# Rotary parts with features on partitions, stacked by DMA, in an attention and FFN block on one core

### What does this kernel compute?

```python
B, S, HID = 8, 512, 512
NH, HD, RD = 16, 128, 64          # heads, head width, rotary width
KVC, QC = 128, 384                # latent widths
def rope(t):                      # t1, t2: the halves of the 64 features
    return concat([t1 * cos - t2 * sin, t2 * cos + t1 * sin], -1)
kv_c = h @ W_kvd + b_kvd
q_c  = h @ W_qd + b_qd
q = concat([heads(q_c @ W_qu + b_qu), rope(heads(q_c @ W_qr + b_qr))], -1)
k = concat([heads(kv_c @ W_ku + b_ku), rope(heads(kv_c @ W_kr + b_kr))], -1)
probs = softmax(causal(q @ k.T / sqrt(HD + RD)))
out = (probs @ heads(kv_c @ W_vu + b_vu)) @ W_o + b_o
```

### What does the change do?

The rotary weights are laid out by halves: of each group of four heads, the 4 x 32 first halves of the features are 128 columns, the 4 x 32 second halves another 128. `spin` makes each such half as one PSUM bank of 128 features x 512 tokens (nine matmuls for a query half, three for a key half). VectorE adds the bias and multiplies with cos and sin (two instructions per bank), GpSimd adds or subtracts (`spin_sum`) and takes the low part (`spin_lo`), ScalarE takes the high part (`spun`). Four DMAs a head (`pack`), on the queue of SyncE, then copy 32 partitions of each half from `qr` and `kr` into the rows of `q2` and `kk` (768 KB a head, SBUF to SBUF), once the scores of the head two before are done; a head's first score waits for them. The transposes of `rope`, the bias matmuls and the second copy in `rq` are gone. The score shift of all 16 heads is a product of its own, once a batch (`shift`), transposed in `shiftT`. Two rows of biases are no longer prepared at the start.

```diff
 # TensorE
-            def rotate(g, t, k, new=False):
...
-                    for m in range(NM):
-                        three(ps[:, 0:QW], [qcT[:, hl, m, tok] for hl in (HI, LO)], [wr[:, hl, m, :] for hl in (HI, LO)], m == 0, False)
-                    nc.tensor.matmul(ps[:, 0:QW], selr[:, 0, :], brow[:, g * QW:(g + 1) * QW],
-                                     start=False, stop=True, skip_group_check=True).then_inc(m_full, 1)
...
+            def spin(n, kind, half, new=False):
+                ps = m_bank()
+                cols = slice(half * HF, (half + 1) * HF)
+                if kind == QQ:
...
                     for m in range(NM):
+                        mm = three(ps[:, :], [wr[:, hl, m, cols] for hl in (HI, LO)], [qcT[:, hl, m, :] for hl in (HI, LO)], m == 0, m == NM - 1)
                 else:
...
+                    mm = three(ps[:, :], [wk[:, hl, o:o + HF] for hl in (HI, LO)], [kvT[:, hl, :] for hl in (HI, LO)], True, True)
+                mm.then_inc(m_full, 1)
+            def shift():
+                ps = m_bank()
+                for m in range(NM):
+                    mm = three(ps[0:NH, :], [gsp[:, hl, m, :] for hl in (HI, LO)], [qcT[:, hl, m, :] for hl in (HI, LO)], m == 0, m == NM - 1)
...
-            def rope(j, k):
-                for t in range(NT):
-                    mm = nc.tensor.transpose(ps[:, t * P:(t + 1) * P], rq[:, k, t, j * P:(j + 1) * P], idf)
             def score(j, i, after_y=False):
                 if i == 0:
                     pe.wait_ge(m_free, pl.since(("q", j % 2)))
+                    pe.wait_ge(pack_in[j % 2], 64 * (pl.at("s") // (2 * NT) + 1))
 # TensorE, the order within a group (stage 0, not the first group)
-                    rope(3, 0)
-                    query(2)
-                    rope(3, 1)
+                    query(h0 + 2)
                     project(3)
-                    if not last:
-                        query(3)
+                if not last:
+                    spin(n + 1, KK, 0)
+                    spin(n + 1, KK, 1)
                 context(0)
 # (stage 1)
                 score(2, 1)
                 if not last:
-                    rotate(g + 1, 0, 0)
+                    spin(n + 1, QQ, 0)
                 turn(1, 2)
                 score(2, 2)
                 if not last:
-                    rotate(g + 1, 0, 1)
-                    rotate(g + 1, 1, 0)
+                    spin(n + 1, QQ, 1)
...
+                query(h0 + 3)
                 context(1)
 # (stages 2 and 3)
                 if not last:
-                    query(0)
-                    rope(0, 0)
-                    rope(0, 1)
+                    query(h0 + 4)
...
                 context(2)
                 turn(3, 0)
                 turn(3, 1)
                 if not last:
-                    query(1)
+                    query(h0 + 5)
                     turn(3, 2)
                     score(0, 0)
 # SyncE
+            def pack(n):
+                k, rows = n % 2, slice(n % GH * 32, (n % GH + 1) * 32)
+                sp.wait_ge(rot_lo, 4 * (n // GH + 1))
+                if n >= 2:
+                    sp.wait_ge(s_full, NT * (n - 1))
+                for l in range(2):
+                    to = slice(64 * l, 64 * l + 64)
+                    sp.dma_start(q2[to, k, :].bitcast(F32), qr[rows, l, :, :].bitcast(F32)).then_inc(pack_in[k], 16)
+                    sp.dma_start(kk[to, k, :, :].bitcast(F32).rearrange("p l s -> p (l s)"),
+                                 kr[rows, :, :, :].bitcast(F32).rearrange("p h l s -> p h (l s)")).then_inc(pack_in[k], 16)
 # ScalarE
-            def rope(j, k):
-                hi_of(kk[:, j % 2, HI, :] if k else q2[:, j % 2, :])
+            def spun(n, kind):
+                act.wait_ge(rot_sum, told["unit", kind, n])
+                for k in range(2):
+                    if n:
+                        act.wait_ge(pack_in[k], 128 * n)
+                for half in range(2):
+                    dst = qr[:, HI, half, :] if kind == QQ else kr[:, half, HI, :]
+                    nc.scalar.activation(dst, tmp[:, kind, half, :], ACT.Copy).then_inc(rot_hi, 1)
 # VectorE
-            def rotate(t, k):
...
-            def rope(j, k):
...
+            def spin(n, kind, half):
...
+                nc.vector.scalar_tensor_tensor(out=tmp[:, kind, half, :], in0=src, scalar=b, in1=cost, op0=ALU.add, op1=ALU.mult)
+                nc.vector.scalar_tensor_tensor(out=tmp[:, kind, 3 - half, :], in0=src, scalar=b, in1=sint, op0=ALU.add, op1=ALU.mult).then_inc(m_free, 1)
 # GpSimd
-            def rotate(t, k):
...
+            def spin_sum(n, kind):
...
+                nc.gpsimd.tensor_tensor(t[:, 0, :], t[:, 0, :], t[:, 2, :], ALU.subtract).then_inc(rot_sum, 1)
+                nc.gpsimd.tensor_tensor(t[:, 1, :], t[:, 1, :], t[:, 3, :], ALU.add).then_inc(rot_sum, 1)
+            def spin_lo(n, kind, half):
+                pool.wait_ge(rot_hi, told["unit", kind, n] - 1 + half)
+                dst = [qr[:, hl, half, :] if kind == QQ else kr[:, half, hl, :] for hl in (HI, LO)]
+                nc.gpsimd.tensor_tensor(dst[LO], tmp[:, kind, half, :], dst[HI], ALU.subtract).then_inc(rot_lo, 1)
 # GpSimd, the order within a group
                 normalise(3, 1)
                 if not last:
-                    rotate(3, 1)
+                    spin_lo(n + 1, QQ, 0)
+                    spin_lo(n + 1, QQ, 1)
                 normalise(3, 2)
```

More of the change, by code:

```diff
@@ L31 @@
 HI, LO = 0, 1
+QQ, KK = 0, 1
 class Place:
@@ L48 @@
         "kv_row": dict(m=1),
-        "rotate": dict(m=1, ab=1),
-        "group": dict(grp=1),
+        "spin": dict(m=1),
+        "shift": dict(m=1),
+        "shiftT": dict(m=1),
         "query": dict(m=1, hi=1, qm=1),
-        "rope": dict(m=1, hi=1),
         "score": dict(s=1),
@@ L230, in build @@
         wp_in = [sem(f"wp_in{i}") for i in range(2)]
+        pack_in = [sem(f"pack_in{i}") for i in range(2)]
         wps_out = [sem(f"wps_out{i}") for i in range(2)]
@@ L530, in rotate @@
                 else:
-                    if t == 0 and new:
+                    if new and half == 0:
                         pe.wait_ge(m_free, pl.since(("latent", NM)))
-                    three(ps[:, 0:KW], [kvT[:, hl, tok] for hl in (HI, LO)],
-                          [wk[:, hl, g * KW:(g + 1) * KW] for hl in (HI, LO)], True, False)
-                    nc.tensor.matmul(ps[:, 0:KW], selr[:, 1, :], brow[:, g * KW:(g + 1) * KW],
-                                     start=False, stop=True, skip_group_check=True).then_inc(m_full, 1)
@@ L543, in query, with shiftT @@
                 for m in range(NM):
-                    mm = three(ps[:, :], [wp[:, j % 2, hl, m, :] for hl in (HI, LO)], [qcT[:, hl, m, :] for hl in (HI, LO)], m == 0, m == NM - 1)
+                    mm = three(ps[0:NH, :], [gsp[:, hl, m, :] for hl in (HI, LO)], [qcT[:, hl, m, :] for hl in (HI, LO)], m == 0, m == NM - 1)
+                mm.then_inc(m_full, 1)
+                pl.done("shift")
+                pl.mark("shift", "m")
+            def shiftT():
+                pe.wait_ge(m_free, pl.since("shift"))
+                ps = m_bank()
+                for t in range(NT):
+                    mm = nc.tensor.transpose(ps[:, t * NH:(t + 1) * NH], sh[0:NH, t * P:(t + 1) * P], idf[0:NH, 0:NH])
+                mm.then_inc(m_full, 1)
+                pl.done("shiftT")
@@ L656, in _ @@
             query(1)
-            pe.wait_ge(sel_ready, 1)
-            pe.wait_ge(raw_lo, NJ)
-            pe.wait_ge(brow_in, 3 * 16)
-            for t in range(NT):
-                rotate(0, t, 0)
-                rotate(0, t, 1)
-            pl.done("group")
-            for j in range(2):
-                rope(j, 0)
-                rope(j, 1)
+            pe.wait_ge(g_lo, 1)
+            shift()
+            pe.wait_ge(raw_lo, EARLY + 1)
+            spin(0, KK, 0)
+            spin(0, KK, 1)
+            shiftT()
+            spin(0, QQ, 0)
+            spin(0, QQ, 1)
             pe.wait_ge(bias_ev, 1)
@@ L669, in _, with group @@
                 score(0, i)
-            def group(g, first, last, more):
+            def group(n, first, last, more):
+                h0 = GH * n
                 turn(0, 0)
@@ L694, in group @@
                     project(0)
-                    rope(2, 1)
                     project(1)
@@ L718, in group @@
                 if not last:
-                    rotate(g + 1, 0, 1)
-                    rotate(g + 1, 1, 0)
+                    spin(n + 1, QQ, 1)
                 turn(1, 3)
                 score(2, 3)
-                if not last:
-                    rotate(g + 1, 1, 1)
-                    rotate(g + 1, 2, 0)
-                else:
-                    if more:
-                        pe.wait_ge(ln_xn, pl.at("xn"))
-                        feature(0)
-                        feature(1)
-                    query(3)
+                if last and more:
+                    pe.wait_ge(ln_xn, pl.at("xn"))
```

(234 more changed lines are left out.)

626 lines of the change are left out of this document (262 added, 364 removed).

### What did one profiled run look like?

The page is one execution under the profiler, slowest core; times in us unless marked ns, Lnnn a source line. Parts: engine busy times, 40 slices in busy tenths (PEclk is TensorE's granted clock), DMA queues, the critical chain, the costliest instruction groups (busy, mean ns, idle before and its releaser), DMA issues.

```text
span 2361.3 us, 36698 instructions
## 1 busy us (share of the span) xinstructions
PE 2209.1 (94%) x12834; PEld 1868.1 (79%) x12834; DVE 1641.7 (70%) x5531; ACT 921.0 (39%) x2286; POOL 872.8 (37%) x1174
## 2 busy tenths in 40 slices
PE   5879999999999999999999999999999999899987
PEld 1258888888878888788888887788887888788876
DVE  3348776777776776677867777777767778777763
ACT  2225443344533444244434445244442444344441
POOL 2124343344344332443433442443424434444412
PEclk8889999999999999999999999999999999999997
DMA  8961222422233221322233222332222322332212
GB/s 323 376 199 42 76 77 103 141 93 77 84 128 97 83 77 68 123 97 77 83 119 135 77 77 95 117 104 77 77 100 102 99 93 83 143 90 83 82 60 104
DMA packets 80134, 256.26 MB, mean 109 GB/s; under 512 B 10096, under 2 KB 10256, under 8 KB 77904
## 3 DMA queue, kind: packets, MB, share of 16 engines
q1 hardware_dynamic: 76368, 242.00, 29.4%
q0 software_dynamic: 3584, 11.91, 1.4%
HBM read 222.81 MB, written 31.08 MB: 108 GB/s over the span
## 4 chain that ended last, share of the span: by engine, by line
PE 54%; DVE 26%; ACT 11%; DMA 4%; issue 3%; POOL 2%; POOLq 0%; DVEq 0%; SPq 0%
PE mb L483 11%; PE mb L485 11%; PE mb L484 11%; DVE pT L1229 4%; DVE sk L1212 4%; ACT pr L909 3%; PE sk L483 3%; PE sk L484 3%; PE sk L485 3%; DVE nb L1215 3%; PE mb L582 2%; PE mb L555 2%; DMA acc<-in_wmod 2%; PE sk L570 2%; PE sk L571 2%
## 5 line engine op out<-in xcount | busy, mean ns | idle before, releaser
L1689 POOL TENSOR_TENSOR pr<-pr,rsm 128x128 f32<-128x128 f32 (+3 forms) x512 | 371.0, 726 | 1034.4 <-DVE rsm L1223 1032.7
L909 ACT ACTIVATE pr<-sk,nb 128x128 f32<-128x128 f32 (+3 forms) x512 | 270.7, 529 | 491.2 <-DVE nb L1215 488.6
L916 ACT ACTIVATE pT<-mb 128x128 fp32r<-128x128 f32 (+3 forms) x512 | 213.8, 435 | 148.2 <-PE mb L582 138.3
L1229 DVE TENSOR_TENSOR pT<-mb,pT 128x128 fp32r<-128x128 f32 (+3 forms) x512 | 237.5, 483 | 23.9 <-ACT pT L916 18.9
L1212 DVE CUSTOM_DVE_ANT_0 sk<-sk,cst 128x128 f32<-128x128 f32 (+3 forms) x512 | 250.6, 489 | 0.7
L1682 POOL TENSOR_TENSOR rr<-rr 128x256 f32<-128x256 f32 x256 | 192.2, 751 | 139.6 <-DVE rr L1180 136.6
L582 PE MATMUL mb<-cst,pr 128*128 128x128 f32 x1280 | 219.2, 279 | 15.7 <-DVE q L1143 9.5
L876 ACT ACTIVATE qa<-mb,qbg 128x512 fp32r<-128x512 f32 x128 | 87.8, 686 | 343.1 <-PE mb L485 188.6
L483 PE MATMUL mb<-wvo,cxT 128*128 128x512 f32 x512 | 211.6, 413 | 8.7 <-DVE acc L1243 4.8
L485 PE MATMUL mb<-wvo,cxT 128*128 128x512 f32 x512 | 202.3, 395 | 0.0
L484 PE MATMUL mb<-wvo,cxT 128*128 128x512 f32 x512 | 202.1, 395 | 0.0
(11 more groups left out here) (211 smaller groups left out, 5858.9 us busy)
## 6 DMA issues: line engine op xcount, KB each, us to landing
wvo<-wvo_d SPq DMA_DIRECT2D x33, 2048.0 KB, 7.9
wp<-wp_d SPq DMA_DIRECT2D x130, 384.0 KB, 3.1
wr<-wr_d SPq DMA_DIRECT2D x33, 780.0 KB, 4.2
xn<-in_x SPq DMA_DIRECT2D x16, 1024.0 KB, 9.1
pT<-base_d SPq DMA_DIRECT2D x8, 2048.0 KB, 7.5
rr<-in_heads_w SPq DMA_DIRECT2D x16, 576.5 KB, 8.1
cxT<-ff_d SPq DMA_DIRECT2D x8, 1056.0 KB, 10.1
wvo_d<-cxT SPq DMA_DIRECT2D x16, 512.0 KB, 8.4
```

The source lines that it names most:

```text
L909: nc.scalar.activation(pr[:, j % 2, o:o + w], sk[i][:, 0:w], ACT.Exp, bias=nb[:, j % 2, i:i + 1], scale=-1.0, accum_out=sm[:, j % 2, i:i + ...
L916: nc.scalar.activation(pTv[:, HI, 0:i + 1, i * P:(i + 1) * P], mb[pl.slot("m")][:, 0:w].rearrange("p (k n) -> p k n", n=P), ACT.Copy).then ...
L1229: nc.vector.tensor_tensor(pTv[:, LO, at[0], at[1]], mb[pl.slot("m")][:, 0:w].rearrange("p (k n) -> p k n", n=P), pTv[:, HI, at[0], at[1]], ...
L1689: nc.gpsimd.tensor_tensor(pr[:, j % 2, o:o + w], pr[:, j % 2, o:o + w], rsm[:, j % 2, i:i + 1].broadcast_to([P, w]), ALU.mult).then_inc(p_ ...
```

### What were the times without the change?

| what | us |
|---|---|
| median of 3 runs (2357.99 to 2366.31) | 2361.3 |
| the profiled execution's own time | 2363.19 |
| its span | 2361.3 |
| TensorE: mean granted clock, share of full | 0.978 |
| chain that ended last, shares | PE 54%, DVE 26%, ACT 11%, DMA 4%, issue 3%, POOL 2% |
| VectorE, `rotate`: L1175, L1176, L1179, L1180 | 105.8 + 71.3 + 19.3 + 71.1 |
| VectorE, `rope`: q2 and kk parts of L1143 | 88.9 + 87.4 |
| ScalarE, `rope`: q and kk parts of L874 | 76.5 + 76.5 |
| GpSimd, `rotate`: L1682, L1683 | 192.2 + 192.5 |
| GpSimd, 128x512 of L1689, one instruction | 1.054 |
| SBUF tile `cxT` from `ff_d` (1056 KB), median to landing | 10.1 |

### Faster or slower?

The edit hardly moved the run time (+0.41%).

The changed kernel took 2372.3 us (median of 9 runs, 2366.5 to 2374.8) against 2361.3 before: 1.0041 times as long, 95% interval 1.0031 to 1.0051. It is slower by 0.4%, where a gain of 4% was forecast.

A forecast was written before the change was run, and what follows sets the result against it. The prediction took TensorE, busy 94% of the span, to set the pace. From 2361 us it took 119 (TensorE) and 8 (setup) and added 25 (waits): 2259, forecast as 2260 us, 2200 to 2325 in 8 of 10 cases.

The forecast's parts named there:

- TensorE's term: TensorE, all 32 groups: 9.9 us of matmuls and transposes become 5.6, about 138 us less; shift adds 19; net 119 off.
- the term for waits: Stacking DMAs, 25 us back: a group's first head waiting on GpSimd's low parts, and queues shared with loads at batch ends.
- the price of a landing: Stacking DMAs: 4 to 6 us for a head's 768 KB, estimated from 384 KB landing in 3.1 us.
- The place that was feared: First head of a group: 10 to 11 us from GpSimd's normalisations to landing, against some 9.6 us of TensorE work.
- 8 us off the setup: Setup at the kernel's start: claimed to get 8 us shorter.
- The other engines: VectorE 250 us less, ScalarE without about half of its rope copies, GpSimd about level: they make room for TensorE.
- The rival that the forecast named: Stacking lands in 9 us or more, 128 heads wait 1.3 us each, 166 us for the 25: 2400 us; slower given 0.09.

### Why was the forecast wrong?

- **The main cause.** The changed kernel is 0.4% slower because TensorE waits for the DMAs that stack the halves, that is, copy each head's rotated halves into `q2` and `kk`. With those DMAs and the waits for them left out, and all other work done (the scores then lack their rotary part), it took 2239.6 us, 132.7 less than the 2372.3 measured. The largest part is one wait a batch, 9.0 to 11.8 us in seven of the eight: three loads, 2.5 MB together, issued on the same queue just ahead of the stacking, made its DMAs land 12.4 us after issue instead of 4.5. With only these loads issued later the kernel took 2287.6 us, 84.7 less, and 3% faster than before.

- **TensorE's term came out right, in part by luck.** The forecast took 56 narrow matmuls and 32 transposes a group against 24 matmuls of 512 columns, 4.3 us a group, and with the new shift product 119 us in all, 14.9 a batch, "nearly all of it on the path" (its 24 x 0.23 is 5.5 us and not 5.6, 3 us in all). Without the stacking the kernel took 121.7 us less than the kernel before, and its batches 258.5 us against 272.9 to 274.0, 14.4 to 15.5 less. But two errors cancel there. In one batch read in both, TensorE's busy time fell by 18.8 us, more than was counted, and its gaps of 0.3 us or more grew by 4.3 without any stacking, for which the forecast had no term; all of these end with VectorE's work, and why they are longer stays open. And that run's first scores do not wait for the first rotation: its first batch ends 20.3 us sooner than before, some 5 more than the others gain.

- **The step that failed is the term for waits, 25 us.** Leaving out the stacking with its waits was worth 133 us, five times as much. The seven waits at the batches' ends, one of the two things that the 25 stood for, make 26.3 us by themselves; what the sum lacked are the 75.4 us in the first groups, the wait at the start and the lower clock behind the gaps. Three errors went into it. First, the price of a landing: 4 to 6 us was estimated from a 3.1 us load in its usual surroundings and taken for all heads. That fits the medians over the execution (4.6 and 3.7 us), not the start of a batch (12.4). Second, one that waits for the stacking was missed: ScalarE may not write the next group's halves before the stacking has read the old ones. It stood still for 11.2 us at 1018.8, with an exponential and a transpose's copy behind it, and TensorE for 9.0. With a second buffer for the halves, the landing still late, the kernel took 2325.7 us, 46.6 less. Third, the price of the lower clock after such a gap (0.52 granted, 1.4 us on one product) was not in the sum; the mean granted clock is 0.959, against 0.978 before and 0.983 without the stacking, so it fell and rose with the gaps.

- **The place that was feared was not the place.** The forecast saw its risk at the first head of a group, whose low parts come late on GpSimd. In the middle of the batches the only gap of TensorE of 0.3 us or more that can be put down to that stacking is one of 0.38 us. At a batch's end, which the forecast did name, it is 3.7 us: GpSimd's last low part ends at 969.6, the four DMAs are issued from 969.6 to 972.6, and the first score starts at 976.3.

- **The setup gave nothing back at its first exponential.** The forecast took 8 us off the setup, where two rows of biases are no longer prepared; no run shows that term by itself. The first exponential's bias comes at 179.0 us, against 177.7 before: the first score waits 15.9 us, to 177.1, for the first rotation (done at 170.1) and its stacking. The forecast had no price for a first head with no earlier group to hide it.

- **The other engines were judged right in direction.** VectorE lost 167.5 us of the 250 forecast, ScalarE 76.8 of its 921.0, GpSimd 36.8. Of VectorE's shortfall 48.8 us are one small instruction that got longer (134.2 to 183.0 us in all). That lengthening cost nothing measurable here: with GpSimd's rotary instructions cut in two, which takes 29.4 us off it, the kernel took 2369.5 us. The waits for the stacking were still in place there.

- **The rival that the forecast named had the right mechanism and the wrong pattern.** It had each of 128 heads wait 1.3 us for a stacking that lands in 9 us, and 2400 us in all, nearer to the 2372.3 than the forecast. Measured were few long waits: one of 9 to 12 us and one of 3.7 to 3.8 in a batch, and 15.9 at the start.

### What carries over to other kernels?

Moving work from a compute engine to DMAs adds a landing time to a chain that had none, so ask of every such DMA what stands ahead of it on its queue at that moment, above all where a stage ends and large loads are issued together. List all that wait for it: not only the reader of what it writes, but also the next writer of what it reads, and what stands behind that writer in its engine's order. Loads that are needed late belong behind DMAs that are needed soon: here this order alone was worth 84.7 us of 2372.3.

### What did the runs show of the hardware?

- VectorE's 128x1 instruction for the exponential's bias, 0.22 us as a rule, lasts up to 1.35 us where GpSimd runs 512-column rotary instructions of 1.3 us, 0.85 where these are cut in two, and 0.70 at most in the kernel before, whose rotary instructions have 256 columns and 0.75 us. The Trainium skill, page "SBUF — State Buffer", section "SBUF: two separate sides", states that the two engines share a port pair as an exclusive lock, held for a whole instruction, where VectorE's instruction has two SBUF inputs and GpSimd's reads SBUF, as both do here; the trace agrees, with the longest durations following the length of GpSimd's rotary instructions.

- Issuing a DMA on SyncE took 0.54 to 1.50 us for each of the four of a head at a batch's end (969.6 to 976.9), and up to 1.67 in the burst, so the four are issued over 3 to 5 us.

- After each of the seven gaps of 9.0 to 11.8 us the granted clock was 0.50 to 0.53 over the next 3 us, the lower of its two levels (1.2 GHz).
